# Splitting the second attention's q and k in the projection that makes them, in a cross-attention and expert kernel

## The chip, the cores and the metric

The kernel runs on one core of a Trainium2 chip. The metric is the device time of the whole program in microseconds. The core has TensorE (PE, with its weight loads as PEld), VectorE (DVE), ScalarE (ACT), GpSimd (POOL) and SyncE (SP), which here only issues DMAs and waits. 16 DMA engines move data between on-chip memory and DRAM.

## The reference

Four sequences of 512 tokens, width 256. The part around the change:

```
x1 = softmax(q k^T / 4, causal) v @ wo + bo + x      # first attention: 16 heads of 16, q from layernorm(x), k and v from ctx
xn = rmsnorm(layernorm(x1)) * gamma1                 # second norm pair
q, k, v = xn @ q_w + q_b, xn @ k_w + k_b, xn @ v_w + v_b   # 16 heads of 64
q, k = rope(q), rope(k)
attn = softmax(q k^T / 8, causal) v                  # second attention, 64 (sequence, head) pairs
... @ o_w + o_b + xn, rmsnorm, shared FFN + top 3 of 31 experts, sum
```

All inputs and the output are 32-bit floats.

## The kernel before

The program is a row of stages, each a block in which the five engines run own instruction streams joined by semaphores, with a barrier behind it: project1, attention (first), project2, attention (second), mix, route, experts, combine. Between stages the large intermediates lie in DRAM scratch tensors.

**Precision.** A TensorE operand in the fp32r type is rounded. Where accuracy matters, a value is split: its high part is the value rounded to fp32r, its low part is the value less the high part. A product of two split values is high by high, plus low by high, plus high by low.

**project2** (lines 849 to 1180) runs over B = 4 sequences with UNITS = 8 units each, so 32 units. A unit is one group of 4 heads of q (even u) or k (odd u): TensorE makes two halves of 128 x 512 (the two rope halves, 12 matmuls), VectorE multiplies each with cos and sin tables (four instructions into `prod`, L1158), GpSimd subtracts or adds the products into `rot[:, u % 4, half, :]` (L1087), and SyncE stores each half to `qs2` or `ks2` (L934). The partitions of a half are 4 heads x 32 rows, so the destination is written as [4 heads, 32 rows, 512]. After every second unit SyncE stores 128 tokens of v to `vs2` (L939), which ScalarE had copied from PSUM into one of two `vout` slots (L983). `rot` has 4 slots. Between the units the norms of the next sequence are made (the functions `aside`), and `x1` and `xn` of each sequence are stored (L921).
At the stage's start VectorE splits the bias of v (L1164, L1166) while GpSimd adds a bias to x (L1080) and then makes the low parts of the three weights (L1092). After it VectorE starts the first sequence's norm chain, which ends in the first unit's matmuls.

**attention(two=True)** (lines 350 to 817) has a step per head r, 64 in all, in passes of 8. SyncE loads q (64 rows) and k (64 rows) of a head into `raw`, one of 4 slots (L447, L448). VectorE's `split` of head r + 1 makes `qa[0:64]`, the high part of q (L782), `ka[64:128]`, the high part of k (L783), `qa[64:128]`, the low part of q (L785) and `km[0:64]`, the low part of k (L787). ScalarE's `split` makes `ka[0:64]` (L723) and `qm` (L724). TensorE's scores of a block are `qa` by `ka` (L609) and `qm` by `km` (L610) into one PSUM bank. It makes four blocks of query rows per head: 512 keys wide into `sc[0]`, 256 wide into `sc[0]` again, then 384 and 128 wide into `sc[1]`. VectorE's `largest` (L772) takes the masked row maxima of each into `mx`; the maxima are cast to fp32r `mxr` (L803), TensorE turns them into a row (L694), ScalarE writes the row into `qm` (L744). Transposed scores with the maximum taken off go to `st` (L617, L619), ScalarE's exp makes `probs` (L732), GpSimd masks and sums them (L575, L588, L593), TensorE multiplies with v (L626). SyncE stores the output (L477) and sums (L480) and loads the expert weights beside it (L469). The first attention uses the same function with `two=False`: its q and k parts come already split from DRAM, in 8 slots.

In the order written for TensorE, the 512-wide score of head r stands first in step r, and it waits until `largest` has read the 256-wide block of head r - 1 out of the same bank:

```
                    ge(pe, reduced, it, 24, 3 * r - (1 if two else 2))
                    score(sc[0][:, :], sl, 3, S).then_inc(scored, 1)
```

In the order written for VectorE, `split(it, r + 1)` stands between `largest` of the 512-wide and of the 256-wide block:

```
                    largest(it, r, sc[0][:, :], 3).then_inc(reduced, 1)
                if two and there(it, r + 1):
                    split(it, r + 1)
                if there(it, r):
                    ge(dve, scored, it, 24, 3 * r + 2)
                    largest(it, r, sc[2][:, 0:2 * P], 1).then_inc(reduced, 1)
```

Of the kernel before, what the change touches and what calls it, by code (L numbers as in the profile page):

```python
# [16 lines left out]
P = 128  # L17
# [5 lines left out]
H = 16  # L23
# [18 lines left out]

KCOL = [0, 512, 1024, 896]
# [306 lines left out]
def attention(nc, c, t, two):  # L350
# [18 lines left out]
    NLOAD = 2 if two else 3  # L369
# [4 lines left out]
    SLOTS = 4 if two else 8  # L374
    OUTS = 2 if two else 1
    with a.stack:
        raw = a.sb("raw", [P, 4, S]) if two else None
# [9 lines left out]
        junk = a.sb("junk", [P, SB, S], BF16)  # L387
        mx = a.sb("mx", [P, 2, SB])
# [4 lines left out]
        ssb = a.sb("ssb", [P, 2, S]) if two else None  # L393
# [12 lines left out]
        set_up, scored, reduced, maxed, turned, row_set, st_done, exp_done = (a.sem(n) for n in (  # L406
            "set_up", "scored", "reduced", "maxed", "turned", "row_set", "st_done", "exp_done"))
# [29 lines left out]
        def _(sp):  # L437
            def load_stacks(it, j):

                for r in range(4 * j, 4 * j + 4):  # L440
                    if two:

                        ge(sp, split_dve, it, 32, 4 * (r - 3))
                        sp.nop(nofuse=True)
                        ge(sp, split_act, it, 16, 2 * (r - 3))
                        sp.nop(nofuse=True)
                        sp.dma_start(raw[0:D2, r % 4, :], stacks_q[8 * it + r]).then_inc(loaded[r], 16)  # L447
                        sp.dma_start(raw[D2:P, r % 4, :], stacks_k[8 * it + r]).then_inc(loaded[r], 16)  # L448
# [24 lines left out]
            def store_quad(it, j):  # L473

                for n in range(OUTS * j, OUTS * j + OUTS):
                    ge(sp, o_copied, it, 2 * OUTS, n + 1)
                    sp.dma_start(out_d[2 * OUTS * it + n], osb[:, n % 2, :]).then_inc(stored[n % 2], 16)  # L477
                if two:
                    ge(sp, s_copied, it, 2, j + 1)
                    sp.dma_start(sums_d[2 * it + j], ssb[0:P:32, j % 2, :]).then_inc(s_stored[j % 2], 16)  # L480
# [24 lines left out]
            def inputs_stored(batches):  # L505

                if two:
                    for i in range(4):
                        sp.wait_ge(c.u_out[i], 32 * 2 * batches)
# [23 lines left out]
            if two:  # L533
                for i in range(2):
                    sp.wait_ge(c.resid_out[i], 16 * 2 * B // 2)
# [68 lines left out]
        def _(pe):  # L604
# [26 lines left out]
            def step(it, r):  # L631
# [4 lines left out]
                if new:  # L636
                    if two:
                        ge(pe, split_dve, it, 32, 4 * r + 4)
                        ge(pe, split_act, it, 16, 2 * r + 2)
# [50 lines left out]
                if mid:  # L690
                    ge(pe, maxed, it, 8, r)
# [25 lines left out]
        def _(act):  # L717
            def split(it, r):
# [3 lines left out]
                ge(act, st_done, it, 24, 3 * (r - 4) + 3)  # L722
                act.activation(ka[0:D2, sl, :], raw[D2:P, r % 4, :], ACT.Copy).then_inc(split_act, 1)  # L723
                act.activation(qm[0:KR + 1, sl, :], raw[0:KR + 1, r % 4, :], ACT.Identity, scale=keep_q[0:KR + 1, 0:1])\  # L724
                   .then_inc(split_act, 1)

            def step(it, r):
# [24 lines left out]
                if p % (4 // OUTS) == 4 // OUTS - 1 and there(it, p):  # L752
# [4 lines left out]
                    if two and n % 2 == 1:  # L757
                        n = n // 2
                        ge(act, s_stored[n % 2], it, 16, 16 * (n // 2))
                        act.activation(ssb[:, n % 2, :], sums[:, :], ACT.Copy).then_inc(s_copied, 1)  # L760
# [7 lines left out]
        def _(dve):  # L768
            def largest(it, r, src, qb):
# [3 lines left out]
                    out=junk[:, qb, 0:n], in0=src, in1=c.mask_qk[:, S - n:S], scale=1.0, scalar=-3e38,  # L773
                    op0=ALU.add, op1=ALU.max, accum_out=mx[:, r % 2, qb:qb + 1])

            def split(it, r):

                sl = r % SLOTS
                q, k = raw[0:D2, r % 4, :], raw[D2:P, r % 4, :]
                dve.wait_ge(loaded[r % 8], 16 * NLOAD * (it + r // 8 + 1))  # L780
                ge(dve, st_done, it, 24, 3 * (r - 4) + 3)
                dve.tensor_copy(qa[0:D2, sl, :], q).then_inc(split_dve, 1)  # L782
                dve.tensor_copy(ka[D2:P, sl, :], k).then_inc(split_dve, 1)  # L783
                ge(dve, split_dve, it, 32, 4 * r + 1)
                dve.tensor_sub(qa[D2:P, sl, :], q, qa[0:D2, sl, :].bitcast(F32)).then_inc(split_dve, 1)  # L785
                ge(dve, split_dve, it, 32, 4 * r + 2)
# [1177 lines left out]
```

## Time and profile before

| | us |
|---|---|
| median of 3 runs | 1354.26 |
| lowest, highest | 1350.6, 1376.8 |
| the profiled execution | 1364.77 |
| its span, first to last instruction | 1362.9 |

The profile is of one execution, about 10 us longer than the median. Its views: the page (busy time of each engine), busy time in chosen windows, groups of instructions by line, waits (who waited for whom), DMA issues, and the timeline. Stretches of the trace, in us from the span's start: project1 to about 114, first attention 114 to 300, project2 306 to 567 (its first q store leaves at 350.0), second attention 567 to 935, mix 935 to 1060, and the experts behind it to 1363. DMA share is the mean busy share of the 16 DMA engines. Granted clock is the share of TensorE's full clock.

### The profile page before, as it was taken

The page shows a single profiled execution, that of the slowest core. Times are in us where ns is not written, and L with a number is a line of the kernel's source. Part 1 is how long each engine was busy: PE and PEld are TensorE (multiplying, and loading weights), DVE is VectorE, ACT ScalarE, POOL GpSimd, SP SyncE. Part 2 cuts the span into 40 slices and gives each one's busy share as a digit, 9 for nine tenths or more (in the row PEclk, how much of TensorE's full clock was granted, in tenths as well). Part 3 has the DMA queues.
Part 4 walks back from the last instruction along what each step waited for, and adds up shares of the span by engine and source line. Part 5 has one row for each costly group of instructions (what it writes and reads, how often), then busy time and mean ns, then how long its engine had stood idle before and what let it go on. Part 6 is the DMA issues. An engine that isn't in the chain of part 4 may idle for free. (4 is left out here: it accounts for less than half of the span.)

```text
span 1362.9 us, 23783 instructions
## 1 busy us (share of the span) xinstructions
PE 1041.7 (76%) x5894; PEld 741.9 (54%) x5895; DVE 829.7 (61%) x2258; ACT 565.8 (42%) x1143; POOL 657.0 (48%) x965
## 2 busy tenths in 40 slices
PE   4845899962997977079999999995679467999832
PEld 2524555531775755056656565663567347999720
DVE  7634677758565653289999999980232683444344
ACT  1224688853022020056767777661122203555400
POOL 3002333334563633147777777773554035666476
PEclk8977899996898988579999999997899758999955
DMA  4564644451443433324443343445896403444444
GB/s 156 182 196 126 185 109 113 107 126 52 158 162 146 144 126 129 125 70 130 117 144 122 117 139 100 139 134 149 217 264 201 144 0 98 132 133 131 108 128 120
DMA packets 177276, 183.25 MB, mean 134 GB/s; under 512 B 62914, under 2 KB 127201, under 8 KB 177218
## 3 DMA queue, kind: packets, MB, share of 16 engines
q1 hardware_dynamic: 157010, 150.79, 37.0%
q0 software_dynamic: 6048, 16.52, 5.0%
q10 hardware_dynamic: 14160, 15.26, 3.7%
q8 instruction: 24, 0.39, 0.1%
q14 instruction: 34, 0.28, 0.1%
HBM read 110.98 MB, written 71.40 MB: 134 GB/s over the span
## 5 line engine op out<-in xcount | busy, mean ns | idle before, releaser
L772 DVE CUSTOM_DVE_ANT_0 a_junk<-a_sc,keep_mask_qk 128x512 bf16<-128x512 f32 (+3 forms) x512 | 230.8, 488 | 79.3 <-PE a_sc L610 71.1
L575 POOL TENSOR_SCALAR_AFFINE_SELECT a_probs<-a_probs 128x128 f32<-128x128 f32 (+1 forms) x384 | 164.0, 431 | 219.1 <-ACT a_probs L732 217.7
L732 ACT ACTIVATE a_probs<-a_st 128x512 f32<-128x512 f32 (+1 forms) x384 | 194.1, 524 | 91.9 <-PE a_st L619 88.4
L626 PE MATMUL a_ob<-a_probs,a_vals 128*32 128x512 f32 (+7 forms) x1024 | 145.1, 457 | 3.2 <-POOL a_probs L575 2.4
L1087 POOL TENSOR_TENSOR rope_rot<-p_prod 128x512 f32<-128x512 f32 x64 | 81.2, 1286 | 130.5 <-DVE p_prod L1158 88.9
L609 PE MATMUL a_sc<-a_ka,a_qa 128*128 128x512 f32 (+3 forms) x256 | 88.5, 356 | 65.3 <-DVE a_km L787 33.7
L1705 POOL DMA_INDIRECT ex_xg<-an,ex_idc x78 | 78.7, 1010 | 58.7 <-issue 53.3
L1777 DVE COPY ex_w<-keep_w 128x514 f32 x78 | 37.3, 478 | 92.0 <-ACT ex_hid L1761 87.1
L1385 PE MATMUL mx_op<-keep_ow,mx_oT 128*128 128x256 f32 x256 | 68.5, 428 | 32.0 <-POOL mx_oT L1405 30.5
L609 PEld LDWEIGHTS a_sc<-a_ka,a_qa 128*128 128x128 f32 x256 | 50.0, 195 | 76.8 <-issue 35.2
L983 ACT ACTIVATE rope_vout<-p_vb 128x512 f32<-128x512 f32 x32 | 18.8, 598 | 163.9 <-DMA vs<-rope_vout 112.6
L619 PE MATMUL a_st<-a_qm,a_km 128*128 128x512 f32 (+3 forms) x256 | 86.7, 340 | 0.0
L593 POOL TENSOR_TENSOR a_part<-a_part,a_probs 128x256 f32<-128x256 f32 (+1 forms) x128 | 81.6, 637 | 10.0
L610 PE MATMUL a_sc<-rope_km,rope_qm 128*128 128x512 f32 (+3 forms) x256 | 66.7, 344 | 24.1 <-DMA rope_qm<-rope_zero 23.7
L617 PE MATMUL a_st<-a_qa,a_ka 128*128 128x512 f32 (+3 forms) x256 | 83.5, 326 | 0.4 <-ACT a_qm L744 0.4
L1737 PE MATMUL ex_hb<-ex_xT,ex_w 128*128 128x128 f32 x624 | 83.8, 278 | 0.0
L619 PE MATMUL a_st<-rope_qm,rope_km 128*128 128x512 f32 (+3 forms) x256 | 73.0, 358 | 12.4 <-DMA a_vals<-vs 8.8
L1746 PE MATMUL ex_yb<-keep_w,ex_hid 128*128 x312 | 80.4, 380 | 0.0
L1385 PEld LDWEIGHTS mx_op<-keep_ow,mx_oT 128*128 128x128 f32 x256 | 54.0, 216 | 44.6 <-POOL mx_oT L1405 23.3
L610 PE MATMUL a_sc<-a_km,a_qm 128*128 128x512 f32 (+3 forms) x256 | 77.9, 330 | 0.0
L1737 PEld LDWEIGHTS ex_hb<-ex_xT,ex_w 128*128 128x128 f32 x624 | 77.3, 195 | 0.1
L619 PEld LDWEIGHTS a_st<-a_qm,a_km 128*128 128x128 f32 x256 | 49.2, 192 | 48.9 <-issue 43.1
(259 smaller groups left out, 2363.6 us busy)
## 6 DMA issues: line engine op xcount, KB each, us to landing
ks<-rope_rot SPq DMA_DIRECT2D x56, 256.0 KB
qs<-rope_rot SPq DMA_DIRECT2D x56, 256.0 KB
o<-a_osb SPq DMA_DIRECT2D x48, 256.0 KB, 2.7
ye<-ex_y SPq DMA_DIRECT2D x78, 128.0 KB
vs<-rope_vout SPq DMA_DIRECT2D x16, 512.0 KB, 12.8
a_raw<-qs SPq DMA_DIRECT2D x64, 128.0 KB
a_raw<-ks SPq DMA_DIRECT2D x64, 128.0 KB
a_vals<-vs SPq DMA_DIRECT2D x16, 512.0 KB, 4.1
```

Of the source, the lines that this page charges most:

```text
L575: return pool.affine_select(out=cols, in_=cols, compare_op=ALU.is_ge, fill=0.0, base=0, pattern=[[0, cols.shape[1]], [1, P]], channel_mult ...
L593: pool.tensor_tensor(rest, rest, probs[:, h % 8, KCOL[kb]:KCOL[kb] + KLEN[kb]], ALU.add)\
L609: pe.matmul(out, qa[:, sl, q], ka[:, sl, k], start=True, stop=False)
L610: return pe.matmul(out, qm[:, sl, q], km[:, sl, k], start=not two, stop=True)
L617: pe.matmul(out, ka[:, sl, k], qa[:, sl, q], start=True, stop=False)
L619: return pe.matmul(out, km[:, sl, k], qm[:, sl, q], start=not two, stop=True)
L626: mm = pe.matmul(ob[M * hh:M * hh + M, P * kb:S], vals[:, n % 2, kb, hq, :], probs[:, (4 * n + hq) % 8, KCOL[kb]:KCOL[kb] + KLEN[kb]], sta ...
L732: act.activation(probs[:, h % 8, lo:hi], st[:, lo:hi], ACT.Exp).then_inc(exp_done, 1)
L772: return dve.tensor_tensor_reduce(out=junk[:, qb, 0:n], in0=src, in1=c.mask_qk[:, S - n:S], scale=1.0, scalar=-3e38, op0=ALU.add, op1=ALU. ...
L1087: pool.tensor_tensor(rot[:, u % ROT, half, :], prod[:, u % 2, 2 * half, :], prod[:, u % 2, 2 * half + 1, :], op)\
L1385: mm = pe.matmul(op[i // 2][:, D * (i % 2):D * (i % 2) + D], oT[:, g % RING, P * i:P * i + P], ow[:, m, :], start=(m == 0 and i % 2 == 0), ...
L1737: mm = pe.matmul(hb[n % 2][:, P * m:P * m + P], w1[:, n % 2, FF * k + P * m:FF * k + P * m + P], xT[:, n % 2, k, :], start=(k == 0), stop= ...
```

## The change

Five edits, in project2 and attention:

1. The split of q and k of the second attention moves into project2. `qs2` and `ks2` get 128 rows per head, high parts in rows 0 to 63 and low parts in rows 64 to 127. ScalarE writes the high part of each rotated half into a new buffer `roth` (`rotated_high`, 64 instructions), VectorE the low part in place of `rot` (`rotated_low`, 64 instructions). Each unit is stored by four DMAs in place of two, two of high and two of low, one unit later in SyncE's order (`store_unit(u - 1)` at unit u). SyncE ends the stage with a wait for the `x1` and `xn` stores, which stood in the second attention.
2. The second attention loads `qa` (128 rows), `ka[0:64]` and `km[0:64]` directly: three DMAs a head. VectorE keeps one copy, `ka[64:128]`, and ScalarE keeps `qm`.
3. Its operand slots are 8, gated by `st_done` of the head 8 before, where they were 4 with 4 of `raw`.
4. GpSimd waits for the bias split (`bias_set` at 4) before the low parts of the weights.
5. In both attentions `largest` writes the maxima straight to `mxr`; the cast is gone, and the wait for `turned` stands before the first `largest`.

To make room, `prod` lies over two of the weights in `wqkv`, `junk` and `ssb` are smaller, and `x1`, `xn` move.

```diff
-    SLOTS = 4 if two else 8
+    SLOTS = 8
@@ attention, SyncE, load_stacks
-                        ge(sp, split_dve, it, 32, 4 * (r - 3))
...
-                        sp.dma_start(raw[0:D2, r % 4, :], stacks_q[8 * it + r]).then_inc(loaded[r], 16)
-                        sp.dma_start(raw[D2:P, r % 4, :], stacks_k[8 * it + r]).then_inc(loaded[r], 16)
+                        ge(sp, st_done, it, 24, 3 * (r - SLOTS) + 3)
+                        sp.dma_start(qa[:, r % SLOTS, :].bitcast(F32), stacks_q[8 * it + r]).then_inc(loaded[r], 16)
+                        sp.dma_start(ka[0:D2, r % SLOTS, :].bitcast(F32), stacks_k[8 * it + r][0:D2, :]).then_inc(loaded[r], 16)
+                        sp.dma_start(km[0:D2, r % SLOTS, :].bitcast(F32), stacks_k[8 * it + r][D2:P, :]).then_inc(loaded[r], 16)
@@ attention, ScalarE, split
-                act.activation(ka[0:D2, sl, :], raw[D2:P, r % 4, :], ACT.Copy).then_inc(split_act, 1)
-                act.activation(qm[0:KR + 1, sl, :], raw[0:KR + 1, r % 4, :], ACT.Identity, scale=keep_q[0:KR + 1, 0:1])\
+                act.activation(qm[0:KR + 1, sl, :], qa[0:KR + 1, sl, :].bitcast(F32), ACT.Identity, scale=keep_q[0:KR + 1, 0:1])\
@@ attention, VectorE, largest, split and step
-                    op0=ALU.add, op1=ALU.max, accum_out=mx[:, r % 2, qb:qb + 1])
+                    op0=ALU.add, op1=ALU.max, accum_out=mxr[:, r % 2, qb:qb + 1])
-                dve.tensor_copy(qa[0:D2, sl, :], q).then_inc(split_dve, 1)
-                dve.tensor_copy(ka[D2:P, sl, :], k).then_inc(split_dve, 1)
-                dve.tensor_sub(qa[D2:P, sl, :], q, qa[0:D2, sl, :].bitcast(F32)).then_inc(split_dve, 1)
-                dve.tensor_sub(km[0:D2, sl, :], k, ka[D2:P, sl, :].bitcast(F32)).then_inc(split_dve, 1)
+                dve.tensor_copy(ka[D2:P, sl, :], ka[0:D2, sl, :].bitcast(F32)).then_inc(split_dve, 1)
+                    ge(dve, turned, it, 8, r - 1)
-                    ge(dve, reduced, it, 24, 3 * r + 3)
-                    ge(dve, turned, it, 8, r - 1)
-                    dve.tensor_copy(mxr[:, r % 2, :], mx[:, r % 2, :]).then_inc(maxed, 1)
@@ project2, SyncE
+            def store_unit(u):
+                b, g, is_k = u // UNITS, u % UNITS // 2, u % 2
+                dst = t["ks2" if is_k else "qs2"][b * H + 4 * g:b * H + 4 * g + 4]
+                for done, src, row in ((rot_high, roth, 0), (rot_low, rot, D2)):
+                    for half in range(2):
+                        sp.wait_ge(done, 2 * u + half + 1)
+                        sp.dma_start(dst[:, row + 32 * half:row + 32 * half + 32, :], src[:, u % ROT, half, :].bitcast(F32))\
+                          .then_inc(u_out[u % ROT], 16)
-                    for half in range(2):
-                        sp.wait_ge(rotated, 2 * u + half + 1)
-                        sp.dma_start(dst[:, 32 * half:32 * half + 32, :], rot[:, u % ROT, half, :]).then_inc(u_out[u % ROT], 16)
+                    if u:
+                        store_unit(u - 1)
...
+            store_unit(UNITS * B - 1)
+            for i in range(2):
+                sp.wait_ge(r_st[i], 16 * 2 * B // 2)
@@ project2, ScalarE
+            def rotated_high(u):
+                if u >= ROT:
+                    act.wait_ge(u_out[u % ROT], 64 * (u // ROT))
+                for half in range(2):
+                    act.wait_ge(rotated, 2 * u + half + 1)
+                    act.activation(roth[:, u % ROT, half, :], rot[:, u % ROT, half, :], ACT.Copy).then_inc(rot_high, 1)
+                    if b + n:
+                        rotated_high(UNITS * b + n - 1)
@@ project2, GpSimd
+            pool.wait_ge(bias_set, 4)
             for i in range(3):
                 low_weight(i)
@@ project2, VectorE
+            def rotated_low(u):
+                for half in range(2):
+                    dve.wait_ge(rot_high, 2 * u + half + 1)
+                    dve.tensor_sub(rot[:, u % ROT, half, :].bitcast(F32R), rot[:, u % ROT, half, :],
+                                   roth[:, u % ROT, half, :].bitcast(F32)).then_inc(rot_low, 1)
                     unit(UNITS * b + n)
+                    if b + n:
+                        rotated_low(UNITS * b + n - 1)
@@ program
-    scratch("qs2", (B * H, D2, S))
-    scratch("ks2", (B * H, D2, S))
+    scratch("qs2", (B * H, 2 * D2, S))
+    scratch("ks2", (B * H, 2 * D2, S))
```

## Rows read from the trace of the kernel before

**Rows 1.** Page of the profile: its first line, and the busy time of each engine

```profile
span 1362.9 us, 23783 instructions
...
PE 1041.7 (76%) x5894; PEld 741.9 (54%) x5895; DVE 829.7 (61%) x2258; ACT 565.8 (42%) x1143; POOL 657.0 (48%) x965
```

**Rows 2.** Busy time in windows, second projection and second attention; columns named in the first row

```profile
core 0: us, PE busy (x) PEld busy (x) DVE busy (x) ACT busy (x) POOL busy (x), PEclk, DMA share, GB/s
350.00:567.00 217.00, 172.11 (x659) 125.70 (x657) 110.74 (x211) 33.58 (x80) 95.56 (x81) 0.90 0.41 136
...
600.00:930.00 330.00, 301.78 (x1962) 197.63 (x1964) 293.83 (x782) 228.84 (x409) 239.54 (x375) 0.99 0.40 122
```

**Rows 3.** DMA issues from 350 to 567 us: count, size of each

```profile
qs<-rope_rot SPq DMA_DIRECT2D x32, 256.0 KB
ks<-rope_rot SPq DMA_DIRECT2D x32, 256.0 KB
vs<-rope_vout SPq DMA_DIRECT2D x16, 512.0 KB, 12.8
```

**Rows 4.** Busy time in three short windows of the second projection, columns as in rows 2

```profile
347.00:351.00 4.00, 4.00 (x16) 2.91 (x16) 2.73 (x4) 0.60 (x1) 2.29 (x2) 0.89 0.53 204
...
387.00:395.00 8.00, 8.00 (x34) 5.80 (x32) 5.29 (x8) 1.20 (x2) 5.73 (x5) 1.00 0.26 98
...
560.00:565.00 5.00, 0.00 (x0) 0.00 (x0) 0.00 (x0) 0.00 (x0) 0.00 (x0) 0.50 0.26 92
```

**Rows 5.** Waits from 345 to 567 us: total us, times, longest

```profile
ACT rope_vout L983 <- DMA vs<-rope_vout: 112.6, 11, 17.6
...
POOL rope_rot L1087 <- DMA qs<-rope_rot: 30.2, 5, 11.1
```

**Rows 6.** Timeline, SyncE's queue, second projection: start, duration, line, count

```profile
356.99 0.70 SPq L939 DMA_DIRECT2D vs<-rope_vout  x1
...
549.64 3.82 SPq L939 DMA_DIRECT2D vs<-rope_vout  x1
...
562.50 3.56 SPq L939 DMA_DIRECT2D vs<-rope_vout  x1
```

**Rows 7.** Waits of TensorE from 579.7 to 935 us, as rows 5

```profile
PE a_sc L609 <- DVE a_mx L772: 28.9, 43, 2.3
```

**Rows 8.** Sum over the windows that make up 579.7 to 935 us

```profile
sum 355.30, PE 318.59 PEld 210.41 DVE 310.88 ACT 241.68 POOL 245.25; mean PE 53.10 PEld 35.07 DVE 51.81 ACT 40.28 POOL 40.88
```

**Rows 9.** Groups of VectorE instructions, 579.7 to 935 us: busy us, mean ns

```profile
L785 DVE TENSOR_TENSOR a_qa<-a_raw,a_qa 64x512 fp32r<-64x512 f32 x63 | 47.5, 754 | 2.0
...
L787 DVE TENSOR_TENSOR a_km<-a_raw,a_ka 64x512 fp32r<-64x512 f32 x63 | 43.4, 689 | 2.0
...
L782 DVE CAST a_qa<-a_raw 64x512 fp32r<-64x512 f32 x63 | 40.2, 638 | 0.0
...
L803 DVE CAST a_mxr<-a_mx 128x4 fp32r<-128x4 f32 x64 | 26.4, 413 | 5.3
```

**Rows 10.** Waits from 114 to 300 us (first attention), as rows 5

```profile
PE a_mrow L694 <- DVE a_mxr L803: 0.2, 1, 0.2
```

**Rows 11.** Timeline at the start of the second projection, columns as in rows 6

```profile
307.50 16.57 DVE L1164 CAST p_bvp<-rope_bv 1x1024 fp32r<-1x1024 f32 x1 [3.58 <-POOL p_bvp L1096]
...
319.02 4.50 POOL L1092 TENSOR_TENSOR p_wl<-rope_wqkv,p_wh 128x2048 fp32r<-128x2048 f32 x1
...
329.00 0.17 DVE L1128 TENSOR_SCALAR p_r<-p_mv 128x4 f32<-128x4 f32 x1
...
341.68 0.79 PE L1033 MATMUL p_ub<-p_xh,rope_qm 128*128 128x512 f32 x1 [1.41 <-DVE p_xlo L1148]
```

**Rows 12.** Timeline of one step of the second attention, columns as in rows 6

```profile
709.09 0.28 PE L610 MATMUL a_sc<-a_km,a_qm 128*128 128x256 f32 x1
...
710.60 0.42 DVE L772 CUSTOM_DVE_ANT_0 a_junk<-a_sc,keep_mask_qk 128x256 bf16<-128x256 f32 x1
...
711.09 0.50 PE L609 MATMUL a_sc<-a_ka,a_qa 128*128 128x512 f32 x1 [0.91 <-DVE a_mx L772]
```

More of the change, by code:

```diff
@@ L41 @@
 SP1 = 3 * D1
+JUNK = [0, P, 3 * P, 6 * P]
 KCOL = [0, 512, 1024, 896]
@@ L368, in attention @@
     PEELED = 2
-    NLOAD = 2 if two else 3
+    NLOAD = 3
     NV = 1 if two else SB
@@ L373, in attention @@
     KS = D2 if two else SP1
-    SLOTS = 4 if two else 8
+    SLOTS = 8
     OUTS = 2 if two else 1
     with a.stack:
-        raw = a.sb("raw", [P, 4, S]) if two else None
         qa = a.sb("qa", [P, SLOTS, S], F32R) if two else None
@@ L392, in attention @@
         osb = a.sb("osb", [P, 2, S])
-        ssb = a.sb("ssb", [P, 2, S]) if two else None
+        ssb = a.sb("ssb", [P, S]) if two else None
         sc = [a.ps("sc0"), a.ps("sc1")]
@@ L405, in attention @@
         rows_set, masked, summed, split_dve, split_act = (a.sem(n) for n in ("rows_set", "masked", "summed", "split_dve", "split_act"))
-        set_up, scored, reduced, maxed, turned, row_set, st_done, exp_done = (a.sem(n) for n in (
-            "set_up", "scored", "reduced", "maxed", "turned", "row_set", "st_done", "exp_done"))
+        set_up, scored, reduced, turned, row_set, st_done, exp_done = (a.sem(n) for n in (
+            "set_up", "scored", "reduced", "turned", "row_set", "st_done", "exp_done"))
         pv_done, o_copied, s_copied = (a.sem(n) for n in ("pv_done", "o_copied", "s_copied"))
@@ L533, in _ @@
             if two:
-                for i in range(2):
-                    sp.wait_ge(c.resid_out[i], 16 * 2 * B // 2)
                 sp.dma_start(c.w1[:, :, DC * FF:], t["L0_ffn_re_b1"]).then_inc(c.w1_in, 16)
@@ L637, in step @@
                     if two:
[L638 to L639 removed]
+                        pe.wait_ge(loaded[r], 16 * NLOAD * (it + 1))
+                        ge(pe, split_dve, it, 8, r + 1)
+                        ge(pe, split_act, it, 8, r + 1)
                     else:
@@ L869, in project2 @@
         bvp, ones = a.sb("bvp", [33, W2], F32R), a.sb("ones", [33, P], F32R)
-        prod = a.sb("prod", [P, 2, 4, S])
+        prod = c.wqkv[:, 0:2, :, :].rearrange("p i k (m n) -> p i (k m) n", n=S)
         ROT = 4
-        rot = c.rot
+        rot, roth = c.rot, c.roth
         vout = c.vout[:, :].rearrange("p (n d) -> p n d", n=2)
@@ L1906, in program @@
             c.oT = rope.sb("oT", [P, 2, DC, S])
-            c.rot, c.vout = rope.sb("rot", [P, 4, 2, S]), rope.sb("vout", [P, 2 * W2])
+            c.rot, c.roth = rope.sb("rot", [P, 4, 2, S]), rope.sb("roth", [P, 4, 2, S], F32R)
+            c.vout = rope.sb("vout", [P, 2 * W2])
             c.qm1, c.km1 = rope.sb("qm1", [P, 8, S], F32R), rope.sb("km1", [P, 8, S], F32R)
             c.zero, c.rows1 = rope.sb("zero", [1, S]), rope.sem("rows1")
-            c.x1, c.xn = rope.sb("x1", [P, 2, SB, D]), rope.sb("xn", [P, 2, SB, D])
             project1(nc, c, t)
```

32 lines of the change are left out of this document (12 added, 20 removed).

## The prediction

> **What bounds the kernel now.** The page [rows 1] comes first. No engine is near its whole span (TensorE 76%, VectorE 61%), so the question is what binds in each of the two stages that are edited. The windows view cuts them out [rows 2]. In the second attention (600 to 930 us) TensorE is busy 301.8 of 330 us and VectorE 293.8: both are nearly full. In the second projection (350 to 567 us) nothing is full, TensorE 172.1 of 217, VectorE 110.7, ScalarE 33.6, GpSimd 95.6, and the DMA share is only 0.41.
>
> That low share misleads. Short windows in which little but the stores of q and k moves show 0.26 of the DMA engines busy, at 98 GB/s early (387 to 395) and at 92 GB/s at the end (560 to 565), where no compute engine does anything at all [rows 4]. 0.26 of 16 is 4 engines. The destination of such a store is [4 heads, 32 rows, 512]. A window with loads whose DRAM side is [8 heads, 16 rows, 512] shows 0.53, 8 engines, at 204 GB/s [rows 4]. So I read it thus: a DMA is spread over as many engines as its outermost dimension has entries, every q and k store lands on the same four, and twelve stand idle. Were successive stores put on different engines, a queue with several outstanding would show more than 0.26. The waits agree that stores hold the stage up [rows 5]: ScalarE waited 112.6 us for v stores to free `vout`, GpSimd 30.2 us for q stores to free `rot`. SyncE's timeline agrees [rows 6]: the last v store issues at 562.50, long after the last matmul, and it takes 3.56 us to issue where the first took 0.70. The queue is full.
>
> The second attention: TensorE waits 28.9 us for VectorE's maxima, 43 times [rows 7], and 36.7 us is all its idle time from the first score to the end, 355.30 less 318.59 [rows 8].
>
> **The change part by part.**
>
> *Stores of q and k.* There are 32 + 32 of them with 256 KB each (262,144 bytes) [rows 3], and the change makes them 128, all of the same [4, 32, 512] shape: 64 more. Price of one: 262,144 bytes at 98 GB/s are 2.67 us, at 92 GB/s 2.85 us [rows 4]. From SyncE's queue: the last two v stores issue 562.50 - 549.64 = 12.86 us apart, with four q and k stores and one v store between [rows 6]. The v store (512 KB, its destination's outermost dimension is 128) at four times 92 GB/s takes 1.4 us, so one of the four takes (12.86 - 1.4) / 4 = 2.87 us. Over the whole stage, (562.50 - 356.99) / 15 = 13.70 us per pair of units, which holds the `x1`, `xn` and input transfers too: (13.70 - 1.4) / 4 = 3.08 us is an upper end. I take 2.8, in the middle of the direct prices: 64 x 2.8 = **+179 us**, bounds 64 x 2.67 = 171 and 64 x 3.08 = 197. Nothing hides it, since the four engines are already busy from 350 to 567 us: 64 x 2.8 + 16 x 1.4 = 202 of 217 us before anything else is counted. The new order of the stores changes neither shape nor number.
>
> The rows show four busy engines at 92 to 98 GB/s. The page "DMA: Bandwidth & Descriptors" of the Trainium skill, section "Why a DMA increments its semaphore by 16 and not by 1", says that the slowest dimension of each side sets how many engines (at most 16) a transfer uses, and that SyncE's queue always takes the lowest-numbered ones, which speaks against this change. The page "SBUF — State Buffer", section "SBUF: two separate sides", gives 436 GB/s for 16 engines, by which (an estimate) a store on four takes 2.4 us and the 64 take 154 us; the sum would be 122 us in place of 147. The trace has its own duration, so that is used.
>
> *The splitting itself in the projection.* ScalarE gets 64 copies and VectorE 64 subtractions of 128 x 512. Nearest rows: a 512-element subtraction takes 754 or 689 ns [rows 9]; 64 x 0.75 = 48 us on each. VectorE comes to 110.7 + 48 = 159 us and ScalarE to 33.6 + 48 = 82 us, in a stage that grows to about 396 us. They lie under the stores: cost 0. Without that cover TensorE's 172 us would bind, and still not these. Behind ScalarE's new waits for a free slot stand the v copies, and behind VectorE's the next unit's products; both have four slots, or some 45 us of stores, to spare. At the start the first store needs one more copy, and at the start of the attention two memsets are twice as long while the first loads wait behind the last stores: +1, bounds 0 and +5. SyncE's new wait for `x1` and `xn` is for stores issued eight units before the end: 0.
>
> *VectorE in the second attention.* Per head it loses 754 + 689 + 638 + 413 = 2494 ns [rows 9], 160 us in all. Its busy time falls from 310.9 [rows 8] to about 151 us. But TensorE, with 318.6 us of work, can only give back its waits. In one step [rows 12] the 256-wide score starts at 709.09 and ends at 709.37; VectorE, still splitting, reads it at 710.60; TensorE starts the next head at 711.09, 0.49 us after that, having idled 0.91. Without the split VectorE could start near 709.5, the release would come near 710.0, and TensorE's own work ends at 711.09 - 0.91 = 710.18: the whole wait goes. So I take **-28**, of the 28.9 us, bounds -20 (a fifth to a third of the steps find a later wait) and -36.7 (all idle time). ScalarE also loses a copy per head; it is not waited for.
>
> *Loads of the second attention.* 256 KB more per head. The window moved 122 GB/s x 330 us = 40 MB [rows 2] for some 61 heads; 16 MB more in 303 us makes 186 GB/s. The outermost dimension is 64 or 128 rows, so all engines take part, and half of them carried 204 GB/s [rows 4]. SyncE issues three DMAs a head in place of two, and the values, output stores and expert weights queue behind them, each with steps to spare thanks to 8 slots. Cost 0; the case in which it is not is a rival.
>
> *Bias split first.* VectorE's cast of a 1 x 1024 row took 16.57 us, from 307.50 to 324.07, and ended just after GpSimd's last weight split, 319.02 + 4.50 = 323.52 [rows 11]: it was held by GpSimd. With GpSimd waiting, it ends some 12 us earlier. The norm chain behind it from 329.00 to the first unit at 341.68 is 12.7 us, so at most 12.7 us is gained. But the chain itself has small VectorE operations that can be held in the same way until GpSimd is done near 326. I take **-4**, bounds 0 and -12.7. The cast row shows 16.57 us of holding. The page "SBUF — State Buffer", same section, says that VectorE operations with two inputs in SBUF are locked out by a GpSimd operation that reads it; by that the gain would be 3 us, otherwise nearer 12.
>
> *Maxima written rounded.* In the second attention counted above. In the first, TensorE waited 0.2 us for the cast [rows 10]: **-1**, bounds 0 and -3. The moved wait for `turned` is for the head two back, turned a step earlier, so nobody behind it is delayed.
>
> **Sum:** 179 + 1 - 28 - 4 - 1 = +147 us. On the profiled span, 1362.9 + 147 = 1509.9. That execution (1364.77) stands 10.5 us above the median of 1354.26, so for the median I say 1354.3 + 147 = **1501 us**. With the bounds: 171 + 0 - 36.7 - 12.7 - 3 = +119 gives 1473; 197 + 5 - 20 = +182 gives 1536.
>
> **Rivals.**
>
> *The new stores are hidden (other side).* If the added stores went to the twelve idle engines, beside the old ones, the stage would stay at 217 us and 28 + 4 + 1 = 33 us would be gained: 1321 us. For it: a DMA share of 0.41 [rows 2]. Against: share 0.26 with the queue full [rows 4, 6]. It decides if a new store costs under 33 / 64 = 0.5 us, a fifth of the measured price.
>
> *The loads eat the attention's gain.* SyncE's bursts of twelve loads delay values and weights, TensorE waits as much as before or more: 1354 + 179 + 1 - 5 = 1529, up to 1560 with 30 us of new waits. Against: 186 GB/s is less than was reached.
>
> *Lighter than priced.* Stores at the faster rate (171), all idle time of TensorE and the full chain gained: 1473, and 1445 if something else is freed, for instance GpSimd no longer held by VectorE.
>
> **How the numbers follow.** Forecast 0.80, with its bounds 1473 to 1536; loads eat the gain 0.09; lighter than 1473 0.06; hidden stores 0.03; a result near no change 0.02. The range 1465 to 1540 takes the forecast's bounds and the near edges of the two neighbours. A measurement can tell about 2% from no change. Slower by over 2%: 0.80 + 0.09 + 0.06 = 0.95; faster 0.03; same 0.02.
>
> **What would show each step.** The projection from its first q store to the attention's first load near 390 us, with DMA share 0.26 over long windows; a pair of units near 24 us in SyncE's queue; TensorE idle for over half of it. The second attention near 328 us from first score to end, VectorE near half busy, TensorE's wait for maxima below 8 us. The cast of the bias near 2 us or 4. I am wrong if windows of pure stores show a share clearly above 0.26, or if TensorE in the attention waits for loads.

## The result and the profile after

| | before | after |
|---|---|---|
| median of 10 runs each, us | 1360.5 | 1472.8 |
| lowest, highest | 1348.4, 1380.7 | 1457.3, 1495.1 |
| span of the profiled execution | 1362.9 | 1491.2 |

The ratio is 1.083, with a 95% interval from 1.0764 to 1.0896: the changed kernel is slower by some 112 us. The profiled executions differ by 128 us instead, since both were disturbed ones, some 11 us (before) and 27 us (after) longer than the mean of the undisturbed, which alone go into the ratio.

The first line and the busy times of the page of after, to be read against [rows 1]:

```profile
span 1491.2 us, 23351 instructions
...
PE 1046.0 (70%) x5894; PEld 744.7 (50%) x5895; DVE 725.3 (49%) x2002; ACT 557.2 (37%) x1143; POOL 616.1 (41%) x965
```

VectorE is busy 104 us less, GpSimd 41 us less with the same 965 instructions, and the kernel takes 128 us more. The windows of after show where (second projection, second attention, then a stretch of the first and two of the second):

```profile
core 0: us, PE busy (x) PEld busy (x) DVE busy (x) ACT busy (x) POOL busy (x), PEclk, DMA share, GB/s
343.80:735.40 391.60, 187.54 (x655) 133.76 (x653) 164.19 (x275) 69.84 (x143) 99.12 (x82) 0.73 0.34 119
749.30:1065.20 315.90, 307.63 (x2048) 207.59 (x2048) 178.54 (x576) 198.35 (x368) 201.92 (x384) 0.98 0.64 182
...
713.00:716.00 3.00, 0.00 (x0) 0.00 (x0) 0.00 (x0) 0.00 (x0) 0.00 (x0) 0.50 0.26 97
...
749.30:759.50 10.20, 8.98 (x30) 6.86 (x31) 5.78 (x21) 4.63 (x6) 0.15 (x1) 0.50 0.94 196
759.50:1063.30 303.80, 298.65 (x2021) 200.73 (x2018) 172.76 (x555) 193.71 (x362) 201.76 (x384) 1.00 0.64 182
```

The projection, from its first q store to the attention's first load, took 217.6 us and takes 391.5. It is more idle than before: TensorE works 188 of 392 us at a granted clock of 0.73, no engine is over half busy, and where only stores run the DMA share is 0.26, as in [rows 4]. The rate there is lower in this execution: 77 to 102 GB/s in the 3 us windows from 704 to 722 us, 90 on average. The attention takes 315.9 us in place of 356.9, with VectorE at 57% in place of 87%.

Cut at the same events in both traces, the 128 us are accounted for:

| stretch | before | after | difference |
|---|---|---|---|
| up to the second projection's first load | 306.2 | 304.7 | -1.5 |
| to its first unit's first matmul | 35.5 | 30.6 | -4.9 |
| to the first q store | 8.3 | 8.6 | +0.2 |
| to the second attention's first load | 217.6 | 391.5 | +173.9 |
| to its first score | 12.2 | 14.0 | +1.8 |
| to the end of its work | 356.9 | 315.9 | -41.0 |
| to the end | 426.1 | 425.9 | -0.2 |

SyncE's queue in after, late in the projection (start, duration of issuing, line, names, count):

```profile
692.36 5.18 SPq L931 DMA_DIRECT2D vs<-rope_vout  x1
697.58 5.90 SPq L916 DMA_DIRECT2D ks<-rope_roth  x2
703.53 4.96 SPq L916 DMA_DIRECT2D ks<-rope_rot  x2
708.53 6.52 SPq L916 DMA_DIRECT2D qs<-rope_roth  x2
715.10 5.38 SPq L916 DMA_DIRECT2D qs<-rope_rot  x2
720.52 2.48 SPq L931 DMA_DIRECT2D vs<-rope_vout  x1
```

In this stretch the queue issues without a pause, eight stores of q and k between two v stores, and one takes 2.5 to 3.3 us to issue where the first v store in [rows 6] took 0.70: each waits for room. Over the whole stage SyncE also waited 43.1 us for ScalarE's high parts and 16.4 us for VectorE's low parts; experiment 1 has neither. The two v stores are 28.2 us apart here (12.86 in [rows 6]); over the stage a pair of units takes 391.5 / 16 = 24.5 us. TensorE's waits from 733 to 1070 us (total us, times, longest), against 28.9 us in 43 waits in [rows 7]:

```profile
PE a_sc L604 <- DVE a_mxr L766: 1.9, 4, 0.9
```

### The profile page after: what moved, and what is told of

It reads as the page before. It is cut to its first block and busy times, and to the rows that moved or that the text cites. A ratio compares the mean times of both kernels' runs of the same rounds, so it can differ in the third digit from the quotient of the medians.

```text
span 1491.2 us, 23351 instructions
## 1 busy us (share of the span) xinstructions
PE 1046.0 (70%) x5894; PEld 744.7 (50%) x5895; DVE 725.3 (49%) x2002; ACT 557.2 (37%) x1143; POOL 616.1 (41%) x965
## 5 line engine op out<-in xcount | busy, mean ns | idle before, releaser
L570 POOL TENSOR_SCALAR_AFFINE_SELECT a_probs<-a_probs 128x128 f32<-128x128 f32 (+1 forms) x384 | 124.2, 331 | 221.3 <-ACT a_probs L726 221.1
L1092 POOL TENSOR_TENSOR rope_rot<-rope_wqkv 128x512 f32<-128x512 f32 x64 | 82.4, 1307 | 272.8 <-DMA ks<-rope_rot 136.7
L1171 DVE TENSOR_TENSOR rope_rot<-rope_rot,rope_roth 128x512 fp32r<-128x512 f32 x64 | 57.9, 926 | 149.2 <-ACT rope_roth L985 147.4
L985 ACT ACTIVATE rope_roth<-rope_rot 128x512 fp32r<-128x512 f32 x64 | 39.4, 628 | 151.7 <-POOL rope_rot L1092 151.5
L1038 PE MATMUL p_ub<-p_xh,rope_qm 128*128 128x512 f32 x128 | 56.6, 443 | 29.1 <-DVE p_xlo L1154 28.1
## 6 DMA issues: line engine op xcount, KB each, us to landing
vs<-rope_vout SPq DMA_DIRECT2D x16, 512.0 KB, 12.2
```

The costliest lines, as they stand in the source:

```text
L570: return pool.affine_select(out=cols, in_=cols, compare_op=ALU.is_ge, fill=0.0, base=0, pattern=[[0, cols.shape[1]], [1, P]], channel_mult ...
L1092: pool.tensor_tensor(rot[:, u % ROT, half, :], prod[:, u % 2, 2 * half, :], prod[:, u % 2, 2 * half + 1, :], op)\
```

## The experiments

All ratios are to the kernel before, run on the same chip, with 95% intervals; medians in us of experiments 1 to 4, of 5 to 8 and of 9 and 10 come from three chips. The diffs are cut to the lines that matter. Experiments 1 to 4 ask what the stores cost and what the rest costs without them, 5 and 6 take the small edits alone, 7 to 10 ask how much of the attention's gain can be had cheaply.

**1. before_double: the number of stores alone.** Every q and k store of the kernel before is issued twice; the second copy lands in 64 added rows that nothing reads.

```diff
 sp.dma_start(dst[:, 32 * half:32 * half + 32, :], rot[:, u % ROT, half, :]).then_inc(u_out[u % ROT], 16)
+sp.dma_start(dst[:, D2 + 32 * half:D2 + 32 * half + 32, :], rot[:, u % ROT, half, :]).then_inc(u_out[u % ROT], 16)
```

> The kernel before with every q and k store issued a second time, the copy going to rows 64 to 127 of a scratch tensor with 128 rows per head; nothing else is done and the copy is never read. Four-engine theory: 64 more stores of [4 heads, 32 rows, 512] at 2.7 to 2.9 us each lengthen the second projection by 172 to 186 us, so about 1350 + 178 = 1530 us, with a DMA share of 0.26 over most of the stage. Rival (what costs is the splitting work on ScalarE and VectorE, or the later store order, and the stores themselves would be hidden): under 1370 us.

Measured: 1506.0 us, ratio 1.1144 (1.1079 to 1.1210). That is some 155 us for 64 stores, 2.4 us each, less than the 172 to 186 us expected and far from the rival's. The windows of before_double, pure stores and the whole stage:

```profile
680.00:684.00 4.00, 0.00 (x0) 0.00 (x0) 0.00 (x0) 0.00 (x0) 0.00 (x0) 0.50 0.26 102
345.40:707.20 361.80, 186.16 (x658) 133.90 (x656) 111.04 (x211) 32.27 (x79) 95.07 (x82) 0.74 0.35 129
```

No arithmetic was added, and the stage went from 217.6 us (in an execution some 11 us longer than most) to 361.8 with the DMA share at 0.26 where only stores run: the loss in the projection comes from the stores. The rival that new stores use idle engines falls. At 102 GB/s a store takes 262,144 / 102,000 = 2.57 us, less than the 2.8 that I took; 64 of them are 164 us, so some 10 us of the added stores fell into time that the four engines had free (an estimate from these two numbers). The same 128 stores took 30 us more in the profiled execution of after, 391.5 us, at its 90 GB/s; that execution was itself some 27 us longer than most, and so the splitting added next to nothing there.

**2 and 3. before_spread and after_spread: the same stores on more engines.** Rows 4 x row + head in place of 32 x head + row, in both kernels, so that the destination of a store is [32, 4, 512]. The columns of the q and k weights are permuted to match when the host lays them out.

```diff
-sp.dma_start(theta[32 * h:32 * h + 32, :]
+sp.dma_start(theta[h:P:4, :]
...
-dst[:, row + 32 * half:row + 32 * half + 32, :]
+dst[:, row + 32 * half:row + 32 * half + 32, :].rearrange("h r n -> r h n")
...
-x[n] = np.moveaxis(w, 4, 2).reshape(x[n].shape)
+x[n] = w.transpose(0, 1, 4, 3, 2).reshape(x[n].shape)
```

> The kernel before with the partitions of a rotated half in the order 4 x row + head in place of 32 x head + row (columns of q_w, k_w and their biases and the rows of the angle table permuted to match), so that a store's destination is [32 rows, 4 heads, 512]; the same bytes, the same packets of 2 KB, the same number of DMAs. Four-engine theory: 32 as the outermost dimension puts each store on 16 engines, some 0.7 us in place of 2.7; the projection stage is then bound by its engines, TensorE's 172 us and the norms, and falls from 217 to 175 to 195 us: about 1350 - 30 = 1320 us. Rival (the queue of SyncE or writing to DRAM bounds the stores, whatever their shape): 1350 us, and a DMA share that stays near 0.26 between the v stores.

> The changed kernel with the same partition order, 4 x row + head, so that all 128 q and k stores have 32 as the outermost dimension. Four-engine theory: the projection stage falls from 391 to 180 to 210 us, now bound by its engines, and the 41 us that the attention gives back become the result: 1465 - 190 = 1275 us, range 1260 to 1300, faster than the kernel before by 4 to 7%. Rival (DRAM writes or the queue are the bound): the stage stays above 300 us and the time above 1370 us. Second rival (ScalarE's and VectorE's splitting in the projection costs once the stores no longer cover it): stage 210 to 250 us, 1300 to 1330 us.

Measured: before_spread 1305.0 us, ratio 0.9667 (0.9608 to 0.9726); after_spread 1302.8 us, ratio 0.9645 (0.9587 to 0.9703). The second projection, first of before_spread, then of after_spread:

```profile
344.40:510.30 165.90, 160.99 (x658) 119.01 (x656) 111.78 (x211) 34.48 (x79) 96.11 (x82) 0.99 0.52 183
```

```profile
342.10:548.10 206.00, 171.55 (x655) 121.49 (x653) 179.68 (x275) 70.69 (x142) 109.60 (x82) 0.94 0.64 230
```

Nothing but the order of the rows was changed, and the stage falls from 217.6 to 165.9 us without the change and from 391.5 to 206.0 with it. Near its end, where again only stores move, after_spread shows nearly four times the share and the rate of before_double's window:

```profile
543.00:547.00 4.00, 0.00 (x0) 0.00 (x0) 0.00 (x0) 0.00 (x0) 0.00 (x0) 0.50 1.02 366
```

So how many engines a store lands on is shown to be what it costs. (The order in which rows reach DRAM changed with it; the share, 0.26 against 1.02, is that of the engines themselves.) The first stage fell further than the 175 to 195 us expected. In before_spread TensorE is busy 161.0 of 165.9 us and waits for nobody: it now binds. In after_spread it doesn't: the stage is 40 us longer, VectorE is busy 179.7 of 206, and the 40 us stand in TensorE's own rows. It waits 21.3 us, 17.7 of them for VectorE (the longest group below); it is busy 10.6 us longer, at a granted clock of 0.94 in place of 0.99; and from its last matmul to the end of the stage 13.1 us pass in place of 4.9.

```profile
PE p_op L1023 <- DVE p_xn L1148: 10.7, 3, 3.6
```

Of the two expectations for after_spread, the stage fits the first (180 to 210 us), the time (1302.8) the second rival's 1300 to 1330. VectorE's subtractions in the projection, in after and in after_spread (busy us, mean ns | idle before), and after_spread's GpSimd products:

```profile
L1171 DVE TENSOR_TENSOR rope_rot<-rope_rot,rope_roth 128x512 fp32r<-128x512 f32 x64 | 57.9, 926 | 149.2 <-ACT rope_roth L985 147.4
```

```profile
L1092 POOL TENSOR_TENSOR rope_rot<-rope_wqkv 128x512 f32<-128x512 f32 x63 | 92.3, 1481 | 89.3 <-DVE rope_wqkv L1164 89.3
...
L1171 DVE TENSOR_TENSOR rope_rot<-rope_rot,rope_roth 128x512 fp32r<-128x512 f32 x64 | 75.3, 1217 | 6.7 <-ACT rope_roth L985 6.7
```

Taken one by one, the 43 subtractions of the two traces with no GpSimd instruction beside them take 690 ns on average, the 29 of after and the 56 of after_spread that overlap one take 1211 and 1292. With the stores out of the way more of them meet GpSimd, hence 1217 ns in place of 926, and GpSimd's products grow too, from 1307 to 1481 ns. With the stores out of the way the change as a whole is worth nothing, 1302.8 against 1305.0 us: 43 us gained in the attention and 5 at the projection's start, 40 lost in the projection. The start of the attention took 2 us more. Its added loads cost nothing: it takes 314.2 us at a DMA share of 0.65.

**4. before_bias: the bias split first, alone.**

```diff
 aside(0, 1)
+pool.wait_ge(bias_set, 4)
 for i in range(3):
     low_weight(i)
```

> The kernel before with only GpSimd's wait for the bias split ahead of the low parts of the weights. The two traces show the first unit's matmuls 4.9 us sooner after the stage's start in the changed kernel (30.6 in place of 35.5 us); if that is passed on to the stores the time is 5 us less, ratio 0.996. Rival: hidden, ratio 1.000.

Measured: 1342.5 us, ratio 0.9914 (0.9881 to 0.9947), some 12 us. The traces show the projection's first unit only 4.9 us sooner: 30.6 us from the stage's first load to its first unit's first matmul, in before_bias as in after, against 35.5. VectorE and GpSimd at the start of the projection in after, against [rows 11]:

```profile
306.00 2.51 DVE L1176 CAST p_bvp<-rope_bv 1x1024 fp32r<-1x1024 f32 x1 [3.57 <-POOL p_bvp L1101]
...
313.86 0.93 DVE L1134 TENSOR_SCALAR p_r<-p_mv 128x4 f32<-128x4 f32 x1
315.34 3.89 DVE L824 TENSOR_TENSOR p_r<-p_r 128x4 f32<-128x4 f32 x1
319.27 4.42 DVE L826 TENSOR_TENSOR p_r<-p_r 128x4 f32<-128x4 f32 x1
...
310.26 8.95 POOL L1097 TENSOR_TENSOR rope_km<-rope_wqkv,rope_qm 128x2048 fp32r<-128x2048 f32 x2 [1.16 <-DVE p_bvp L1178]
319.17 4.49 POOL L1097 TENSOR_TENSOR p_wl<-rope_wqkv,p_wh 128x2048 fp32r<-128x2048 f32 x1
```

The cast is free of GpSimd (16.57 to 2.51 us), and 9 to 13 us later two operations on 4 elements a row take 3.89 and 4.42 us where before they took 0.16 each. They end at 319.23 and 323.69, as GpSimd's second and third weight split do (319.21 and 323.66): the holding moved to them. This is why only 5 of the 12.7 us came. The timed ratio gives more than the expected 0.996. The fastest executions of the two kernels, 1338.4 and 1344.5 us, are only 6 us apart, and those of the kernel before that the ratio is made of spread over 19 us; whether the other 7 us are more than that spread, no run shows.

**5. before_max: the rounded maxima alone**, in the kernel before.

```diff
-accum_out=mx[:, r % 2, qb:qb + 1])
+accum_out=mxr[:, r % 2, qb:qb + 1])
...
-dve.tensor_copy(mxr[:, r % 2, :], mx[:, r % 2, :]).then_inc(maxed, 1)
```

> The kernel before with only the maxima written straight to the fp32r tile, in both attentions, and the cast gone. Theory: the cast took 413 ns of VectorE in each of 64 heads of the second attention, 26 us, but it stood behind the last maximum and ahead of the next head's first; TensorE's wait for the maxima (28.9 us) shrinks by part of it, some 5 to 15 us, and nothing changes in the first attention: ratio 0.99 to 0.996. Rival (VectorE is the bound of the second attention as a whole): 26 us less, ratio 0.981. Second rival (not on the path): 1.000.

Measured: 1356.7 us, ratio 0.9949 (0.9896 to 1.0002). The attention took 354.1 us in place of 356.9. TensorE's wait from 587 to 941 us in before_max:

```profile
PE a_sc L609 <- DVE a_mxr L772: 29.6, 49, 2.3
```

The ratio lies where it was expected (0.99 to 0.996), but not clear of no change. The wait, which was to shrink by 5 to 15 us, is what it was (28.9 us). The cast of the maxima wasn't its cause, then; of what the change takes out of VectorE's step, the split's instructions are left.

**6. combo: spread stores, bias first and rounded maxima**, the diffs of 2, 4 and 5 in one kernel. The split stays in the attention.

> The kernel before with the partition order 4 x row + head for the stores, the bias wait and the rounded maxima; the splits stay in the second attention. From the runs so far: 1305 us with the order alone, 9 us less with the bias wait (ratio 0.991), and 5 to 15 less with the maxima: 1280 to 1292 us. If the maxima give nothing: 1296 us.

Measured: 1294.0 us, ratio 0.9531 (0.9469 to 0.9593), just above the 1280 to 1292 us expected. The medians put it 11 us below before_spread, the ratios some 18 (each is uncertain by 8); the two small edits gave 12 and some 7 us alone, the latter within its noise. The attention is as it was (355.4 us, VectorE busy 300.4, TensorE's wait for the maxima 30.1).

**7. combo_late: combo, and VectorE splits the next head after the 256-wide maximum instead of ahead of it.** It tests whether the position of the split alone causes the wait.

```diff
-if two and there(it, r + 1):
-    split(it, r + 1)
 if there(it, r):
     ge(dve, scored, it, 24, 3 * r + 2)
     largest(it, r, sc[2][:, 0:2 * P], 1).then_inc(reduced, 1)
+if two and there(it, r + 1):
+    split(it, r + 1)
```

> As the run before, and VectorE's split of head r + 1 moved behind the maximum of the 256-wide block of head r, whose bank TensorE waits for. Theory (TensorE waits there only because VectorE's four splitting instructions stand ahead in its order): the wait for the maxima falls from some 29 us to under 10 without moving any work, the second attention from first score to end falls from 357 to 325 to 340 us, and the time to 1265 to 1280 us. Rival (VectorE is full, 311 of 357 us, and the wait only moves to the next maximum or to the splits of the next head): no gain against the run before, 1280 to 1292.

Measured: 1592.1 us, ratio 1.1718 (1.1639 to 1.1796). Both expectations were wrong by some 300 us. TensorE's waits from 510 to 1160 us in combo_late:

```profile
PE a_sc L609 <- DVE a_km L787: 188.7, 63, 3.2
...
PE a_sc L609 <- DVE a_mxr L772: 1.4, 2, 0.9
```

One step of it:

```profile
701.95 0.42 DVE L772 CUSTOM_DVE_ANT_0 a_junk<-a_sc,keep_mask_qk 128x256 bf16<-128x256 f32 x1 [4.42 <-PE a_sc L610]
...
704.13 1.40 DVE L787 TENSOR_TENSOR a_km<-a_raw,a_ka 64x512 fp32r<-64x512 f32 x1
...
705.75 0.79 PE L609 MATMUL a_sc<-a_ka,a_qa 128*128 128x512 f32 x1 [3.15 <-DVE a_km L787]
```

The wait for the maximum did go, as I had said. But the next head's first score needs the split, and that now starts only after this head's 256-wide score and its maximum: TensorE and VectorE take turns, and VectorE idles 4.42 us before the maximum in this step, 296.3 us in 104 waits over the stage. The stage took 292 us more than combo's. The waits grew by some 160 us; the other 132 are TensorE's busy time, 450.7 us for the 2048 matmuls that took 318.6 in combo, at a mean granted clock of 0.71:

```profile
515.40:1162.90 647.50, 450.69 (x2048) 274.18 (x2048) 311.25 (x765) 246.31 (x428) 242.50 (x384) 0.71 0.21 65
```

**8. after_mix: after_spread, with GpSimd making the low part of each second half**, behind its products of the next unit.

```diff
-for half in range(2):
+for half in range(1):
     dve.tensor_sub(rot[:, u % ROT, half, :].bitcast(F32R), rot[:, u % ROT, half, :],
...
+half = 1
+pool.wait_ge(rot_high, 2 * u + half + 1)
+pool.tensor_tensor(rot[:, u % ROT, half, :].bitcast(F32R), rot[:, u % ROT, half, :],
+                   roth[:, u % ROT, half, :].bitcast(F32), ALU.subtract).then_inc(rot_low[half], 1)
```

> The changed kernel with the partition order 4 x row + head, and the low part of the second half of each unit made by GpSimd in place of VectorE. In the run with the order alone VectorE was busy 180 of the 206 us of the projection, its 64 subtractions took 1.22 us each against 0.69 for 128 x 512 with nothing beside them, and the time was 1303. Theory (VectorE is the stage's bound, and it and GpSimd hold each other up): VectorE loses over 38 us, GpSimd goes from 110 to some 152, the stage falls to 175 to 190 us and the time to 1272 to 1288 us. Rival (GpSimd becomes the bound, since its instructions take 1.3 us and more each): stage 200 us or over, 1297 us or more.

Measured: 1290.8 us, ratio 0.9513 (0.9445 to 0.9581), between the two expectations. The stage is 191.1 us: 15 us back of the 40, with VectorE busy 143.0 and GpSimd 147.9. VectorE's subtractions fell to 843 ns, although each of the 32 overlaps a GpSimd instruction; why they are held less here, the runs don't show.

**9 and 10. q_only and q_only_pool: only q is split in the projection.** From after_spread; k is stored unsplit, so there are 96 stores of q and k, and split per head in the attention: one copy by ScalarE, one copy and one subtraction by VectorE. In q_only_pool GpSimd makes q's low parts. The core of both:

```diff
-for done, src, row in ((rot_high, roth, 0), (rot_low, rot, D2)):
+for done, src, row in ((rotated, rot, 0),) if is_k else ((rot_high, roth, 0), (rot_low, rot, D2)):
...
+act.activation(ka[0:D2, sl, :], km[0:D2, sl, :].bitcast(F32), ACT.Copy)
...
 dve.tensor_copy(ka[D2:P, sl, :], ka[0:D2, sl, :].bitcast(F32))
+dve.tensor_sub(km[0:D2, sl, :], km[0:D2, sl, :].bitcast(F32), ka[0:D2, sl, :].bitcast(F32))
```

> The changed kernel with the partition order 4 x row + head, and only q split in the projection; k is stored unsplit as before and split in the second attention, where VectorE keeps the copy and one subtraction a head and ScalarE two instructions. Theory: the attention needs only part of VectorE's time back, since TensorE bounds it once VectorE is below some 4.8 us a head (it falls from 5.4 to about 3.6), so the attention stays near 315 us from first score to end; the projection carries half the splitting, 32 subtractions and copies, and falls from 206 to 175 to 190 us: 1268 to 1290 us. Rival (the last subtraction stands ahead of the maximum that TensorE waits for, so the wait comes back): attention 335 us or more, 1295 us or more.

> As q_only, with q's low parts in the projection made by GpSimd. VectorE is then at its 112 us of the kernel before there and GpSimd at 96 + 32 x 2 x 1.3 / 2 to 180 us, that is 138 with one instruction of 1.3 us per half and unit pair, 180 if each is held to twice that. Theory: stage 166 to 178 us, attention as in q_only, 1258 to 1275 us. Rival (GpSimd or the chain through ScalarE and GpSimd bounds the stage): 185 us or more, no better than q_only.

Measured: q_only 1282.3 us, ratio 0.9409 (0.9321 to 0.9497); q_only_pool 1279.1 us, ratio 0.9401 (0.9316 to 0.9487). Projection and attention in q_only:

```profile
344.70:525.80 181.10, 163.20 (x656) 117.75 (x654) 146.22 (x243) 52.83 (x111) 102.22 (x82) 0.99 0.60 213
535.80:853.70 317.90, 307.87 (x2048) 207.91 (x2048) 236.99 (x639) 223.84 (x427) 222.43 (x384) 0.98 0.49 155
```

With half of the work left in the attention nearly all of its gain stays: 317.9 us against 314.2, and the wait for maxima is 3.7 us in 5 waits. The projection pays 15 us for the split in place of 40. Moving q's low parts on to GpSimd freed VectorE (116.5 us busy), but the stage hardly moved, 179.0 us, and the time missed the 1258 to 1275 expected: neither engine binds there now. The 13 us above before_spread's 165.9 are again in TensorE's rows: 6.8 us of waits where before_spread has none, 1.9 us more busy time, and 9.3 us in place of 4.9 from the last matmul to the end of the stage. Both kernels are about 6% faster than the one before, the fastest of this study.

## Why the prediction was right, and where it wasn't

The direction was right and the median of 1472.8 lies in the range, 28 us below the 1501 that was forecast. The mechanism held: stores on four engines. The sum came out too high: +112 us measured against +147, and below the +119 of the forecast's own bounds. That the median still stands at their 1473 us comes from the kernel before, which measured 1360.5 here and 1354.3 there. The outcome lies where "lighter than priced" had put it, since two terms were mis-sized, the stores by 24 us and the attention by 13.

**Stores.** The trace of after gives +173.9 for the stage, against +179. That agreement is partly luck: by the ratio of the timed runs, 64 added stores cost 155 us (before_double), so the term was mis-sized by 24 us. The step that failed is the price of 2.8 us, read from windows of 92 to 98 GB/s [rows 4] in an execution that was itself some 11 us longer than most, and applied to every added store as if none found the four engines free; pure stores run at 102 GB/s in before_double. The lower bound of 171 us was too high for the same reason. The estimate from the pages of the Trainium skill in the prediction, 154 us, agrees with the 155 measured, but not for its own reason alone: it takes four engines at 109 GB/s, the pure stores ran at 102. That the outermost dimension decides is shown by before_spread and after_spread, as the page "DMA: Bandwidth & Descriptors" of the Trainium skill, section "Why a DMA increments its semaphore by 16 and not by 1", says.

**Splitting in the projection.** Cost 0 was right for the changed kernel, where the stores cover it. "Without that cover TensorE's 172 us would bind, and still not these" was wrong: in after_spread the stage takes 206 us with VectorE busy 179.7. The failed step is the 0.75 us per subtraction, taken from another stage and without asking what GpSimd does beside it. Alone a subtraction takes 0.69 us; with GpSimd's products beside nearly half of them the mean was 0.93 in after, with them beside 56 of 64 it was 1.22 in after_spread, 64 x 0.47 = 30 us more than I had put down.

**The attention.** -41.0 against -28, and beyond the bound of -36.7. The wait went as I said, 28.9 to 1.9 us. The bound was the mistake: the prediction held that TensorE "can only give back its waits", but its busy time fell too, from 318.6 to 307.6 us for the same 2048 matmuls. So 27 us are the wait and 11 are TensorE's busy time, 38 of 41. The 11 have two parts. The first is the granted clock. The kernel before from its first score on: three stretches at the half clock, then the rest of the stage at full clock:

```profile
579.80:593.70 13.90, 10.47 (x36) 8.31 (x37) 10.95 (x32) 6.51 (x10) 0.67 (x2) 0.50 0.21 57
600.50:603.90 3.40, 3.40 (x17) 3.21 (x15) 3.31 (x7) 1.78 (x3) 2.44 (x5) 0.50 0.26 77
610.70:614.10 3.40, 3.40 (x10) 1.44 (x8) 3.23 (x7) 0.60 (x1) 1.89 (x4) 0.50 0.30 73
614.10:935.00 320.90, 292.53 (x1937) 189.90 (x1936) 280.31 (x745) 222.51 (x398) 229.33 (x359) 1.00 0.41 124
```

TensorE was busy 17.3 us at the half clock here and 9.0 us in after, which has one such stretch, up to 759.50 (windows above). At full clock either would be half as long, so the clock accounts for some 4 us of the 11. The two short stretches also stand in before_spread and in combo, which have the waits, and not in after_spread and q_only, which don't; no run changed the clock alone.

The second part is at full clock, where the matmuls take 151.0 ns of busy time each in before (292.53 us for 1937) and 147.8 in after (298.65 us for 2021), though each kind lasts as long as it did. What differs is how far neighbours overlap. In [rows 12] the next head's first score begins after a wait and adds all of its 0.50 us. In after it begins before its predecessor ends:

```profile
903.76 0.28 PE L614 MATMUL a_st<-a_qm,a_km 128*128 128x256 f32 x1
903.88 0.49 PE L604 MATMUL a_sc<-a_ka,a_qa 128*128 128x512 f32 x1
```

It adds 0.33 us. At full clock 42 of these scores began after a wait in before and 3 in after: 39 x 0.16 = 6 us. A wait cost TensorE its length and this overlap. VectorE's part, busy 178.5 and not 151 us, was off as well: the copy that it keeps grew from 686 to 875 ns, 12 us in all, and the durations that the prediction took off had overlapped with their neighbours (VectorE's instructions in this stage of before last 347.8 us one by one and keep it busy 310.9). GpSimd, whose busy time the prediction left alone, fell from 245.3 to 201.9 us: its 128 masks of 128 x 128 took 592 ns on average before and 293 after.

**Bias.** -4.9 in the trace against -4. The small operations with two inputs were held, 3.89 and 4.42 us, as the page "SBUF — State Buffer" of the Trainium skill, section "SBUF: two separate sides", has it. The timed ratio of before_bias gives -12, within the bound of -12.7; 7 us of it are not explained.

**Maxima, start, loads.** The stretches up to the second projection gave -1.5, but over all traces of this study they end between 301.2 and 306.2 us, so the -1 of the first attention is not resolved. The start of the attention gave +1.8 (bounds 0 and +5). Loads cost nothing: the attention moves 182 GB/s with no wait of TensorE for a load. In the second attention the rounded maxima were counted with the rest; alone they gave 3 us.

**Sum.** 155 (before_double) + 2 - 41 - 5 = +111, measured +112.

**Signs named.** Projection near 390 us: 391.5. DMA share 0.26 where stores run alone: yes. A pair of units near 24 us: 24.5 on average. TensorE idle for over half: 52% idle. Attention near 328: 315.9, wrong. VectorE near half busy: 57%. Wait for maxima below 8: 1.9. Bias cast near 2 us: 2.51.

## What to carry to other kernels

A DMA share of 0.26 beside a queue that never pauses is four full engines, not an idle machine: look at the outermost dimension of the transfer before adding any; here the same rows written with 32 outermost in place of 4 took 52 us off the kernel's projection. Work moved off a bound engine is worth what its new place charges: here all of it cost as much as it gained (after_spread), and half of it kept nearly all of the gain at 15 us in place of 40 (q_only). Before moving an instruction behind a wait on an in-order engine, ask which other engine needs its result, since TensorE's wait of 30 us became one of 189 (combo to combo_late). And the idle time of a nearly full engine is no upper bound for what its waits cost, since its busy time shrank with them, by 11 us beside 27.

## What the runs showed of the hardware that I had not expected

- A short wait costs TensorE more than its length: the first 512-wide score behind one added 0.50 us of busy time, and 0.33 without one, since it then overlaps the matmul before it. With the waits gone, 2048 matmuls took 307.6 us in place of 318.6, some 6 us by this and some 4 by the granted clock, which was full from 10 us after the first score in place of 34. With waits of 3.0 us a head (combo_late) the mean clock was 0.71 and the same matmuls took 450.7 us.
- VectorE and GpSimd slow each other over a whole stage: subtractions 926 to 1217 ns, GpSimd's products 1307 to 1481 ns, once the stores no longer spaced them apart. Subtractions with no GpSimd instruction beside them stayed at 690 ns.
- An operation on 128 x 4 elements took 3.89 and 4.42 us beside a GpSimd operation of 4.5 us, where it takes 0.16 otherwise.
